# A graph layer on one core: the mixing's row scale in the fourth piece of its slot, its spread at the front of the next slot

**Trace summary.** How to read it: one execution, slowest core, us unless ns; L and a number is a source line. 1 busy time by engine, 2 the same in 40 slices (tenths; PEclk the granted TensorE clock), 3 DMA queues, 4 the chain that set the end, 5 groups by cost and what they waited for, 6 DMA issues and landing times. The chain is left out here.

```text
span 2015.9 us, 26865 instructions
## 1 busy us (share of the span) xinstructions
PE 1524.3 (76%) x6004; PEld 1018.5 (51%) x6005; DVE 1562.6 (78%) x2935; ACT 950.3 (47%) x2128; POOL 1071.1 (53%) x1010
## 2 busy tenths in 40 slices
PE   1480774888778788888787877878887178999998
PEld 1360662455545555555555554545554145665666
DVE  5658652789878787787878786969898677898977
ACT  0230002656565555555555555555746344555452
POOL 1701604477767676767676767676770366212210
PEclk9995876999998999999999999999999689999999
DMA  8634612467666666666666666666672543111203
GB/s 229 113 106 146 171 33 69 132 222 248 233 207 226 209 219 216 211 219 209 218 210 219 209 217 211 218 210 222 219 256 105 179 128 104 63 56 38 63 16 131
DMA packets 152363, 338.33 MB, mean 168 GB/s; under 512 B 30100, under 2 KB 110388, under 8 KB 145856
## 3 DMA queue, kind: packets, MB, share of 16 engines
q0 software_dynamic: 42384, 121.60, 21.8%
q10 hardware_dynamic: 20976, 121.38, 16.3%
q1 hardware_dynamic: 88896, 94.27, 14.6%
HBM read 193.52 MB, written 142.83 MB: 167 GB/s over the span
## 5 line engine op out<-in xcount | busy, mean ns | idle before, releaser
L1462 POOL DMA_INDIRECT ring<-table_d,src_sb x800 | 864.7, 1081 | 355.9 <-issue 235.7
L1770 PE MATMUL bank<-ring,rS 128*128 128x264 f32 x1600 | 450.4, 424 | 128.2 <-DVE ring L1559 48.7
L1770 PEld LDWEIGHTS bank<-ring,rS 128*128 128x128 f32 x1600 | 310.3, 204 | 279.9 <-issue 159.2
L1655 ACT ACTIVATE ring<-bank 128x264 f32<-128x264 f32 x800 | 300.2, 392 | 190.7 <-PE bank L1770 167.4
L1559 DVE TENSOR_TENSOR ring<-ring,rS 128x1056 f32<-128x1056 f32 x200 | 251.0, 1255 | 1.5 <-ACT rS L1648 1.5
L2246 PE MATMUL bank<-ring,sde 128*128 128x256 f32 x800 | 183.5, 388 | 10.3 <-ACT sde L2185 10.3
L1296 DVE RECIPROCAL r<-r 128x256 f32<-128x256 f32 x104 | 182.0, 1750 | 2.3
L2232 PE MATMUL bank<-sde,ring 128*128 128x512 f32 (+1 forms) x416 | 176.3, 581 | 4.5 <-ACT sde L2185 3.4
L1246 DVE TENSOR_TENSOR r<-r 128x512 f32<-128x512 f32 x169 | 117.0, 692 | 75.1 <-ACT r L1143 30.3
L2246 PEld LDWEIGHTS bank<-ring,sde 128*128 128x128 f32 x800 | 154.4, 195 | 38.8 <-ACT sde L2185 12.4
L951 PE MATMUL bank<-r,rS 128*128 128x512 f32 x312 | 163.5, 653 | 0.8 <-ACT r L1079 0.7
(11 more groups left out here) (393 smaller groups left out, 2335.5 us busy)
## 6 DMA issues: line engine op xcount, KB each, us to landing
sums_d<-ring ACTq DMA_DIRECT2D x50, 2176.0 KB, 8.4
rS<-rel_dst_d SPq DMA_DIRECT2D x50, 512.0 KB, 4.0
ring<-table_d,src_sb POOLq DMA_INDIRECT x800
table_d<-ring SPq DMA_DIRECT2D x13, 544.0 KB, 3.0
xn_d<-r SPq DMA_DIRECT2D x1, 6656.0 KB
r<-xn_d SPq DMA_DIRECT2D x13, 512.0 KB, 9.4
fx_d<-r ACTq DMA_DIRECT2D x13, 512.0 KB, 7.8
rS<-xn_d SPq DMA_DIRECT2D x12, 512.0 KB, 3.9
```

Of the source, the lines that this page charges most:

```text
L1462: g_.indirect_dma_start(out=rows[:, q, c, :], out_offset=None, in_=L["table_d"], in_offset=bass.IndirectOffsetOnAxis(ap=src_sb[:, t:t + 1] ...
L1655: act(rows[:, q, c, :].rearrange("p (h r) -> p h r", r=ROW)[:, :, 1:ROW], Z[z_of[q * NC + c]].rearrange("p (h r) -> p h r", h=H), ACT.Copy ...
L1770: mm(Z[z_of[n]], S[:, k % 2, e, :], rows[:, q, c, :].rearrange("p (h r) -> p h r", r=ROW)[:, :, 1:ROW], start=True, stop=True)\
```

**Timings so far.**

| what | before |
|---|---|
| time, median of 3 runs (lowest to highest) | 2020.09 us (2016.72 to 2022.48) |
| the profiled execution: its time, its span | 2017.65 us, 2015.9 us |
| granted TensorE clock, mean of the span | 0.91 |
| busy: TensorE, VectorE, ScalarE, GpSimd | 76%, 78%, 47%, 53% |
| VectorE idle before L1273 (the scale's first instruction), 400 to 1450 us | 48.8 us in 10 turns, ended by L1126 |
| VectorE idle before L1246 (adds of squares), same stretch, ended by L1143 | 27.1 us in 22 |
| VectorE idle before L1291 (the denominator), whole span | none |
| TensorE idle before L1770 (sums), same stretch, ended by messages L1559 | 48.7 us in 57 |
| one-hot L1548, messages L1559, reciprocal L1296, each one | 689 ns, 1255 ns, 1750 ns |

**Reference program.**

```python
h   = relu(batchnorm(logmap0(proj(x)) @ w_qkv))     # 768 columns: queries, keys, values
t   = logmap0(proj(proj(expmap0(h))))                # a scale of the whole row
s   = pw(dw(t))                                      # 32 x 32 blocks
t2  = logmap0(proj(expmap0([t, s])))                 # a second scale of the whole row
q, k, v = split(t2);  q, k = relu(q), relu(k)
out = v * sum(k * q) / (v + 1e-15)                   # within each group of 32
fx  = proj(expmap0(logmap0(proj(expmap0(out))) @ w_res + b_res))
```

**Modification.**

`dve_scale` moves from the third to the fourth piece of slot 0 on VectorE, and the values' product of chunk 2 moves from the fourth piece to the third. `pe_spread` moves from the front of the fourth piece of slot 0 to the front of the first piece of slot 1 on TensorE. Nothing is added or left out.

```diff
@@ pe_slot
             elif q == 1 and p < 3:
+                if p == 0:
+                    self.pe_spread(pe, i)
                 if self.more(i):
                     self.pe_in(pe, i + 1, 3 + p)
@@ pe_q0
         if p == 0:
             self.pe_key(pe, i, 3)
-        elif p == 3:
-            self.pe_spread(pe, i)
         if p and self.more(i):
             self.pe_in(pe, i + 1, p - 1)
@@ dve_q0
         elif p == 2:
+            self.dve_ov(v, ch, i, 2)
+        else:
             self.dve_scale(v, ch, i)
-        else:
-            self.dve_ov(v, ch, i, 2)
             self.dve_ov(v, ch, i, 3)
             if self.more(i):
                 self.add_square(v, self.sqa, self.sqa_added, i + 1, 0)
```

**After the run.** Slower: a run takes 2.0% more time than it did.

| | before | after |
|---|---|---|
| time, median of 4 runs (lowest to highest) | 2018.4 us (2011.67 to 2022.48) | 2054.57 us (2051.58 to 2057.42) |
| ratio after to before, 95% interval | | 1.0196 (1.0167 to 1.0225) |
| span of the profiled execution | 2015.9 us | 2054.2 us |
| granted TensorE clock, mean | 0.91 | 0.902 |
| length of a turn, mean of the 4th to the 12th | 98.98 us | 102.42 us |

The change costs 36 us, some 2%. These two medians stand as 1.0179; the ratio in the table is nearer to what the median of 13 further runs of the kernel before gives (2015.21 us: 1.0195, 39 us). Nine turns at 3.44 us more make 31 us of it, and 7.5 us have come up ahead of the 4th turn. A turn is counted from the first of the transposes (L941) to the next turn's. It takes 98.98 us in the mean before; the "about every 88 us" said ahead of the prediction is wrong, and no sum rests on it.

A forecast was written before the change was run, and what follows sets the result against it. TensorE was taken to set the pace at the seam of each turn's first two slots. The sum 3.0 - 1.5 - 0.2 = 1.3 us in 13 turns gave 17 us, taken as 15: 2035 us, between 2021 and 2046 us.

The forecast's parts named there:

- the kernel becomes slower, as VectorE's wait ahead of the scale comes back ahead of the denominator: Seam of a turn's first two slots: VectorE's wait moves to the denominator; slower by over 0.3% with a chance of 0.76.
- the filled idle time is worth nothing: VectorE, ahead of the row scale: 2.6 us of work fills the idle stretch, but the removed wait returns before the denominator.
- The denominator 3.0 us later: VectorE at the seam: the spread ends near 776 behind TensorE's fourth piece, so the denominator starts 3 us later than now.
- 1.49 us of idle time: VectorE behind the denominator: idle time of the add at 776.78, said to take up half of the delay.
- 0.24 us of TensorE's slack: TensorE takes up the messages ending at 781.33 only at 781.57, so 0.24 us of the remaining 1.5 us is absorbed.
- nothing behind the denominator absorbs the delay: VectorE after those messages: nearly without gaps through two slots, so 1.3 us a turn remains.
- TensorE's own work is only reordered: TensorE in all 13 turns: its work is only put in another order, with no cost of its own in the sum.
- Some of the loss made good at the next turn's roots: ScalarE's roots of the next turn: some of the 17 us may be made good, so 15 us is taken.

**Why the prediction had the direction and not the size.**

The main cause is the place of the spread on TensorE. Behind the sums and destination scores of slot 0's last piece it is done only 1.8 us a turn after VectorE used to start the denominator, and VectorE, which has almost no gap in the two slots behind, carries that to the end of the turn. With the spread alone moved the kernel took 2052.72 us against 2054.57 us for the full change. With VectorE's exchange alone it took 2016.39 us, level with the kernel before in that comparison (2015.21 us). The rest of the 36 us is TensorE's clock, which was at 1.2 GHz on other work than before, and in the mean of nine turns for 17.8 us of a turn in place of 14.0; why it falls where it does stays open.

- That the kernel becomes slower, as VectorE's wait ahead of the scale comes back ahead of the denominator: right. The wait of 48.8 us (400 to 1450 us) shrank to 9.4 us, and 31.5 us appeared ahead of the denominator, with none before. The Trainium skill, "PSUM — Partial Sum Buffer", section "Engine vs sequencer instructions", says that matmuls "start and complete in program order"; the trace agrees, as the spread (789.11 us) starts right behind the destination scores that were written ahead of it, though its diagonal had been made 7 us before.
- That the filled idle time is worth nothing: right, and stronger than I had it. Most of it was given back at once, since ScalarE's square held VectorE up for 2.2 us; with VectorE's exchange alone the denominator came 0.67 us earlier and the time did not move.
- The denominator 3.0 us later, of which 1.49 us of idle time and 0.24 us of TensorE's slack take up all but 1.3 us: the two sizes were wrong, and their errors cancelled. The lag measured 1.77 us at the denominator in a turn whose seam ran at 2.4 GHz, and 1.77 to 1.84 us through the next 55 us. In 13 turns that is 23 us, and the sum would have given 2043 us, still inside the range. Both sizes came from one turn whose spread met the low clock (1.95 us for two records, 1.03 us in a usual turn), while only 1.2 us were taken off for the spread. There TensorE was 1.7 us later against VectorE than usual, and the 1.49 us of idle time stood only there; in the usual turn it is 0.23 us. The spread's own median, which stood beside it, was the warning.
- That nothing behind the denominator absorbs the delay: right. The lag is the same to 0.1 us from slot 1 to slot 3.
- "TensorE's own work is only reordered": the step that failed, and the one that put the time outside the range. I gave TensorE's work the same durations in its new order. In the usual turn after, the second group of sums of slot 3 took 3.65 us against 2.04 us, at a mean granted clock of 0.57 against 1.00, and ScalarE's last root of the turn stands behind it, so all of the 1.6 us reached the turn's end. In four of nine turns the low clock also lay on matmuls ahead of the spread, which took 3.4 to 3.6 us in place of 1.9. In the mean of nine turns the turn grew by 3.44 us and not by 1.3 us: by 2.07 us up to the denominator and by 1.37 us behind it.
- Some of the loss made good at the next turn's roots, 2 us in all: not seen as such. Where the low clock lay alike in the front of the turn, the scale started 19.17 us into it after and 19.22 us before. In the mean of nine turns it started 0.48 us earlier after, and the turns that make this mean have the slow stretch ahead of the scale shorter or earlier.

That the clock makes up a part of the difference is shown by filling TensorE's idle time with extra matmuls, one kernel without the change and one with it: 2007.42 us and 2024.92 us, 17.5 us apart in place of 36. There the stretch behind the denominator, which the change had made 1.37 us longer in the mean turn, was longer by 0.02 us, and the one from the scale to the denominator still by 1.73 us. That the low clock is not bound to one group is shown by filling ahead of that group alone: the group took 2.02 us again, the low clock fell on products 11 us later (3.36 us in place of 1.88), and the time was 2050.04 us.

How the 36 us divide is an estimate. The seam at 2.4 GHz costs 1.8 us a turn (10.6 us from scale to denominator against 8.8), which makes 23 us in 13 turns, and leaves 13 us for the clock, or 16 us if the loss is taken as 39 us. The 17.5 us of the filled pair are not the seam alone: in the filled kernel with the change less of the low clock lay ahead of the scale, and this gave back 0.93 us in the mean turn.

Of the clock's two levels the Trainium skill, "TensorE: Matmul & The Clock Gate", section "What's actually happening", names two states, 1.2 and 2.4 GHz. The trace agrees: in both kernels every stretch is recorded at 0.5 or at 1.0, and the 0.57 above is a mean over both.

**What to carry to other kernels.**

Before an instruction is moved to fill an idle stretch, look at what the consumer behind it waits for on the other engine: here 4 to 6 us of idle time a turn were filled for no gain, and one matmul put behind 3 us of unrelated work (sums and destination scores) cost 1.8 us a turn. Take the durations and the slack of a loop from several turns, and hold a row against its line's median before a sum is built on it. Where TensorE's granted clock changes within a turn, a shift of 2 us can put the slow stretch onto work that others wait for, as it did here, so a forecast from durations alone needs a range for that, some 1.5 us a turn here.

**What the hardware showed that I had not expected.**

The low clock can recur in the same place turn after turn. In six turns running of the kernel before, from 845 us on, two stretches of 6.8 us at 0.5 start 8.8 to 9.0 us and 56.6 to 56.7 us into each turn of 99 us. In the kernel after, the nine turns from 555 us on have one more, of 3.4 us, 84 to 85 us into the turn, while the first of the two is there not the same in each. It can also change by a pattern: with VectorE's exchange alone the turns from 745 us on alternate between 99.2 to 99.5 us with a slow spread and 98.5 us with a fast one, and the filled kernel without the change has turns of 99.4, 97.8 and 96.2 us in rotation, with 10.2, 6.8 and 3.4 us of them at 1.2 GHz. Extra matmuls whose results nothing reads made the kernel before faster by 8 us (0.9957, 0.994 to 0.9973): in one turn of each TensorE was busy for 85 us in place of 79, at a mean clock of 0.97 in place of 0.93.

At the start of a turn ScalarE stands for over 5 us (49.2 us in nine turns of the kernel before) without a wait that the profile shows, ahead of its first copies. This is its timeline in the kernel before:

```profile
845.20 0.59 ACT L1114 ACTIVATE r<-bank 128x512 f32<-128x512 f32 x1
851.19 1.08 ACT L1079 ACTIVATE r<-bank 128x512 f32<-128x512 f32 x2 [5.40 <-issue]
```

TensorE then waits for it (3.9 us ahead of L1770 in the turn that follows), and the first of the two slow stretches lies right behind. The gap is in both kernels alike, and its cause wasn't tried.
